# A vision tower on one core: four unread matmuls per image, around the transposes of the maxima, left out

### What does this kernel compute?

```python
q = (h @ Wq).reshape(Bb, Ss, H, Dh)
k = (h @ Wk).reshape(Bb, Ss, H, Dh)
v = (h @ Wv).reshape(Bb, Ss, H, Dh)
scores = jnp.einsum('bqhd,bkhd->bhqk', q, k) / jnp.sqrt(jnp.float32(Dh))
attn = jax.nn.softmax(scores, axis=-1)
ctx = jnp.einsum('bhqk,bkhd->bqhd', attn, v).reshape(Bb, Ss, Dd)
x = x + ctx @ Wo
```

### What was edited?

The function keep_clock and both of its calls in the round of TensorE are removed. Nothing else differs.

```diff
-        def keep_clock(n):
-
-
-            for _ in range(n):
-                t_.matmul(acc[:, 3, :], ident16[:], sel[:, 0, 0:2, :].rearrange("p a b -> p (a b)"), start=True, stop=True)
-
         def first_scores(i, ss):
...
             if a_:
                 splat_states(i + 1)
             if b_:
-                keep_clock(2)
+
                 maximum_rows(i)
-                keep_clock(2)
+
             if a_:
                 splat_output(i + 1)
             if b_:
```

### What does the profiler show before the change?

How to read it: one execution, slowest core, us unless ns; L and a number is a source line. 1 busy time by engine, 2 the same in 40 slices (tenths; PEclk the granted TensorE clock), 3 DMA queues, 4 the chain that set the end, 5 groups by cost and what they waited for, 6 DMA issues and landing times.

```text
span 1358.6 us, 27806 instructions
## 1 busy us (share of the span) xinstructions
PE 1061.3 (78%) x8438; PEld 740.0 (54%) x8439; DVE 877.2 (65%) x1728; ACT 432.1 (32%) x830; POOL 556.5 (41%) x544
## 2 busy tenths in 40 slices
PE   0001489999999999999999862499999999999940
PEld 0001345544555555544555431389999999989930
DVE  5999667767787887777877628435554444444427
ACT  0000123444443444444443431233333333333300
POOL 6111223444443545444344431345555555555420
PEclk9999579889999999999999975699999999999975
DMA  8111111111111111111111002012222222222129
GB/s 209 62 62 39 62 48 34 45 63 46 59 57 62 40 45 62 62 46 62 54 62 53 32 27 30 28 58 69 69 69 69 69 73 74 69 73 67 39 83 311
DMA packets 70472, 89.74 MB, mean 66 GB/s; under 512 B 15888, under 2 KB 61360, under 8 KB 69296
## 3 DMA queue, kind: packets, MB, share of 16 engines
q1 hardware_dynamic: 62048, 67.13, 15.7%
q0 software_dynamic: 8400, 22.32, 5.5%
HBM read 58.23 MB, written 31.20 MB: 66 GB/s over the span
## 4 chain that ended last, share of the span: by engine, by line
PE 65%; DVE 17%; issue 10%; DMA 3%; SPq 1%; POOL 1%; ACT 1%; DVEq 0%; POOLq 0%; ACTq 0%
PE acc L1684 15%; PE big L1674 15%; PE acc L1477 9%; DVE work L1092 5%; PE big L1487 4%; PE big L1451 4%; PE big L1468 4%; PE big L1452 3%; PE big L1454 2%; DVE work L1087 2%; DMA work<-y_rows 1%; DMA expert_w<-in_L_tok_bd 1%; PE px L1404 1%; PE px L1437 1%; DVE expert_w L911 1%
## 5 line engine op out<-in xcount | busy, mean ns | idle before, releaser
L1684 PE MATMUL acc<-expert_w,work 128*128 x1872 | 213.4, 275 | 5.1 <-DVE work L1320 4.9
L1674 PE MATMUL big<-work,expert_w 128*128 128x256 f16 x1872 | 214.1, 275 | 3.0 <-ACT work L844 3.0
L851 ACT ACTIVATE work<-big,work 128x256 f32<-128x256 f32 x312 | 122.2, 475 | 276.6 <-DVE work L1320 236.9
L1674 PEld LDWEIGHTS big<-work,expert_w 128*128 x1872 | 184.7, 99 | 26.1 <-issue 3.4
L1684 PEld LDWEIGHTS acc<-expert_w,work 128*128 128x128 f16 x1872 | 183.0, 98 | 27.0 <-issue 5.5
L1331 DVE SCALAR_TENSOR_TENSOR work<-acc,work 128x256 f32<-128x256 f32 x78 | 29.4, 419 | 194.0 <-PE acc L1684 188.4
L1092 DVE TENSOR_REDUCE work<-big 128x4 f32<-128x1024 f32 x128 | 149.0, 1216 | 5.5 <-PE big L1468 5.4
L583 POOL TENSOR_TENSOR work<-work,halfneg 128x2 f32<-128x2 f32 x48 | 35.2, 734 | 267.5 <-DVE work L1023 267.5
L776 ACT ACTIVATE work<-big 128x1024 f32<-128x1024 f32 x128 | 126.7, 1024 | 54.9 <-PE big L1468 54.3
L1477 PE MATMUL acc<-work 128*32 128x256 f32 x1024 | 130.6, 411 | 0.0
L1468 PE MATMUL big<-work 64*128 64x256 f16 x1024 | 100.4, 286 | 26.0 <-DVE work L1087 16.5
(11 more groups left out here) (262 smaller groups left out, 1760.7 us busy)
## 6 DMA issues: line engine op xcount, KB each, us to landing
work<-in_L_ffn_W SPq DMA_DIRECT2D x32, 512.0 KB, 4.0
work<-y_rows SPq DMA_DIRECT2D x32, 256.0 KB, 4.1
expert_w<-in_x SPq DMA_DIRECT2D x4, 1024.0 KB, 5.1
rec_rows<-expert_w SPq DMA_DIRECT2D x4, 1024.0 KB, 4.0
work<-rec_rows SPq DMA_DIRECT2D x16, 256.0 KB, 2.8
h_rows<-work SPq DMA_DIRECT2D x16, 256.0 KB, 2.2
x_rows<-work SPq DMA_DIRECT2D x16, 256.0 KB, 2.2
m_rows<-work SPq DMA_DIRECT2D x16, 256.0 KB, 2.2
```

What stands on the lines that cost most here:

```text
L851: last = s.activation(hf[:, f, :], big[:, half, k * TT:(k + 1) * TT], ACT.Gelu_apprx_tanh, bias=b1e[:, bass.ds(e * FC + f, 1)], scale=1.0 ...
L1674: last = t_.matmul(dst, w[:, bass.ds(e * (NC * F) + (c * F + f * P), P)], x[:, c, :], start=(n == 0 and c == 0), stop=(n == 2 and c == NC ...
L1684: last = t_.matmul(acc[:, 2 * t, :], x[:, f, t * P:(t + 1) * P], w[:, bass.ds(e * (FC * D) + f * D, D)], start=(f == 0 and n == 0), stop=( ...
```

### How fast was the old version?

| what | us |
|---|---|
| time, median of 3 runs | 1358.95 (1352.86 to 1370.3) |
| span of the profiled execution | 1358.6 |
| TensorE busy, matmuls (PE) | 1061.3 (78%) |
| TensorE busy, weight loads (PEld) | 740.0 (54%) |
| VectorE busy | 877.2 (65%) |
| ScalarE busy | 432.1 (32%) |
| GpSimd busy | 556.5 (41%) |
| matmuls of line 1514 (keep_clock), 64 of them | 283 ns each (median) |

### Faster or slower?

The kernel now needs 2.7% more time.

| | before | the four left out |
|---|---|---|
| time, median of 4 runs each | 1364.62 us (1352.86 to 1373.28) | 1399.68 us (1387.32 to 1407.47) |
| span of the profiled execution | 1358.6 us | 1385.5 us |
| mean granted clock of that execution | 0.917 | 0.89 |

The ratio of the times is 1.0269, with a 95% interval from 1.0209 to 1.0329: the kernel became slower by 2.7%. The prediction was 1364 us, at most 1388.

A forecast was written before the change was run, and what follows sets the result against it. TensorE was taken to set the pace of the image stage. From 1359 us, 5 came off for the second pair and 10 were added for four rounds losing the clock: 1364 us, between 1350 and 1388.

The forecast's parts named there:

- what bounds the stage: Image stage, about 160 to 790 us: TensorE sets the pace, busy 35.66 of 38.07 us in an undisturbed round.
- the price of the path: Between transposes and splat output matmuls: the second pair lies in the chain of waits; removal gives 0.32 us x 16 = 5 us.
- the first pair off the path: Ahead of the transposes: the first pair costs nothing; without it idle time grows from 0.65 to about 1.0 us.
- the way and the place of the clock loss: Where TensorE waits for the maxima: it becomes idler there, so more rounds lose the clock, costing 10 us.
- How much idler TensorE would be: In the stretch where TensorE waits for the maxima: idler by about 1.3 us of work per image.
- the number of further rounds: Image stage: some four more rounds lose the clock, beside about six that already show a fall.
- the price of a fall: Image stage: one fall of the clock costs about 2.4 us, a round taking 40.51 us instead of 38.07.
- The strong way to a loss: Image stage: nine further rounds lose the clock for twice as long, 9 x 4.8 = 43 us, less 5, ending at 1397 us.
- A slowdown by over 2%: Whole kernel: slower by over 2% had a chance of 0.15, against 0.84 for within 2%.

### Why was the prediction wrong?

**The main cause.** The change took out two unread matmuls on either side of the transposes of the maxima. The kernel became slower by 2.7% (1.0209 to 1.0329) because TensorE's clock fell for longer in the image stage, and it did so because the two unread matmuls ahead of the transposes of the maxima were gone. They stood in a wait of TensorE for VectorE. With only these two left out, and the pair behind the transposes kept, the kernel took 1404.25 us against 1360.3 (ratio 1.0301); with only the pair behind left out it took 1363.72 us (0.9977, 0.9924 to 1.003). With eight unread matmuls in that wait it took 1338.78 us (0.9838), and 13 of its 15 rounds ran at the full clock throughout.

**Right: what bounds the stage, and the price of the path.** The prediction had TensorE set the pace of the rounds, the first pair off the path, and the second pair on it with 0.32 us a round, 5 us in all. Rounds at the full clock fell from 37.70 to 37.33 us and from 38.04 to 37.66, about 0.37 us each, and the second pair's link of 0.32 us is missing from the chain of waits.

**Right: the way and the place of the clock loss.** It named the stretch in which TensorE waits for the maxima as the one that becomes idler and expected more low clock from it. The idle time ahead of the transposes grew from 0.65 to 0.97 us per image. With the four matmuls issued 3.4 us or more behind the start of the transposes, in a stretch without idle time, the kernel took 1414.55 us (ratio 1.04): the same work elsewhere did not hold the clock. How much idler TensorE would be was overstated: the prediction has about 1.3 us of work per image, but the rows have 0.39 us busy for each pair, and in rounds at the full clock TensorE was busy 35.00 us instead of 35.66, so 0.66 less.

**Right in the traced execution alone: the number of further rounds.** The prediction said four. Of 15 rounds, cut from one image's transposes to the next, 7 were touched (had a mean clock below 0.97) before and 11 after. But the traced execution was the fastest of four, with 1387.32 us; the others took 1399.6 to 1407.47 us at a lower mean clock. Their 12 to 20 us more are two to four further rounds at 5.2 us each; that is an estimate, as no trace shows those executions. The prediction gave no working for its four, so the agreement is in part luck.

**The step that failed: the price of a fall.** The prediction charged 4 x 2.4 = 10 us for the clock. The term was 2.4 us for a round that loses the clock, read off a single round, the one before with a mean clock of 0.96 that took 40.51 us instead of 38.07, and it left the rounds already touched at their old price. The traces show 5.2 us in its place. In the thirteen rounds behind the first and ahead of the last, the sum goes so:

| | before | after |
|---|---|---|
| rounds touched | 5 | 10 |
| their sum above the mean full-clock round | 16.4 us | 51.7 us |
| each | 3.3 us | 5.2 us |
| mean full-clock round | 37.83 us | 37.54 us |

The full-clock rounds give back 13 x 0.29 = 3.8 us, so the thirteen rounds grew by 51.7 - 16.4 - 3.8 = 31.5 us; the first and the last shrank by 4.4, which makes the 27.1 us measured. Two things were missed. After the change every touched round in the middle had a mean clock of 0.88 or 0.84 and took 41.88 to 43.73 us; none had 0.96, while three of the five before did. A mean of 0.96 over 40.5 us stands for (1 - 0.96) x 2 x 40.5 = 3.2 us at the lower level, 0.88 over 41.9 us for 10.1, and 0.84 over 43.3 us for 13.9. Counted by these, the typical fall became three to four times as long, not only more frequent. And the rows for it were at hand: the early rounds of the kernel before, with 0.88, took 41.97 and 42.0 us, so a price of 4 us and more was on show. The prediction counted about six rounds with "such a fall", mostly early ones; of the seven only three are early, and just those have the long falls (mean clocks 0.81, 0.88 and 0.88), while the other four have the short one. With 5.2 us for each of the four further rounds, and the seven already touched raised by 5.2 - 3.3 = 1.9 us each, the same sum is 1359 - 5 + 21 + 13 = 1388 us. That is the time of the traced execution, 1387.32 us. The median, 1399.68 us, lies another 12 us higher, and how much of that is the number of rounds and how much their price stays open.

**The strong way to a loss was in the text, with too small a chance.** The prediction gave 1397 us for nine further rounds at 4.8 us each; the time was 1399.68 us. That falls would last longer was right; that there were nine more is not shown: the one trace has four more, and the rounds already touched dearer too. A slowdown by over 2% had a chance of 0.15.

**What the Trainium skill says beside this.** "TensorE: Matmul & The Clock Gate", section "A second HAM failure mode: psum-queue depth-cycling", describes a kernel that cycles through the banks of PSUM and in which TensorE "micro-idles between MM groups frequently enough that HAM oscillates" between half and full clock (MM is a matmul, HAM the hardware monitor that gates TensorE's clock). The trace agrees with that kind of fall, though the waits here are for VectorE and ScalarE: in the 7.5 us ahead of one, from 439.00 to 446.50 us, TensorE was busy for 5.88 us, its waits were 1.04 (begun a little ahead of 439.00), 0.20 and 0.97 us, and the clock was 0.50 from 447 to 460 us.

**Open.** Why a fall lasts about 3 us in some rounds and 10 to 14 in others is not settled; the long ones seen start some 1 to 4 us behind the transposes. The short ones of 3.4 us start 7.3 to 8.0 us behind, and each of them begins less than 0.8 us after another wait of TensorE for VectorE, of 0.99 us (line 1087). That wait stands in every round at the full clock as well, with eight unread matmuls too, so by itself it brings no fall. The same holds for the wait for the maxima: in the trace without the four it was 0.98 us in the four rounds that did not lose the clock, too. What decides in which round the clock falls is not known. Nor is it known how few matmuls in the wait would do: two held the clock in part (runs from 1342.41 to 1380.18 us), eight nearly always.

### What carries over to other kernels?

Before taking work of TensorE out of a wait, look at the granted clock of each round of the loop: if some rounds already run below the full clock, as 7 of 15 did here, the work may be worth more than its time. Price a fall by the worst of the rounds already on show, not by the mildest, and count the ones already touched again, as they can grow longer. Unread matmuls cost nothing only where they fit into a wait: eight in a wait of 0.98 us won 1.6% (0.9776 to 0.99). With four moved from that wait and its end to a dense stretch the kernel lost 4.0%, of which the emptied wait alone makes 2.7 to 3.0%.

### What did the runs show of the hardware?

- TensorE fell to 1.2 GHz with no single wait longer than 1.04 us in the 7.5 us ahead, and stayed there for 13 us while it was busy for 12.22 of them.
- 0.32 us of idle time at one place of a round of 37 us changed how many rounds are touched, one trace each: 7 of 15 with 0.65 us there (9 of 15 in an execution of 1372.48 us without the pair behind the transposes), 11 of 15 with 0.97, 15 of 15 at 0.98 us with the pair behind the transposes kept, and 2 of 15 with eight matmuls in that place.
- The place of the same four matmuls is worth 54 us: 1360.3 us with them 1.04 us ahead of the transposes and 0.22 us behind their start, 1414.55 with them in the dense stretch 3.4 to 6.0 us behind it.
